# Expert rows in jobs of 256 and 128 in place of slots of 128, with the up matrices copied by unit

**Profiler page.** One profiled execution on the slowest core, in us unless ns is written; L12 is line 12 of the kernel. 1 busy time (PEld: TensorE's weight loads), 2 busy tenths in 40 slices (PEclk: granted clock), 3 DMA queues, 4 the chain that ended last, 5 costly groups with the idle time before them and its releaser, 6 DMA issues.

```text
span 1395.0 us, 37478 instructions
## 1 busy us (share of the span) xinstructions
PE 1358.5 (97%) x13436; PEld 1166.4 (84%) x13436; DVE 929.6 (67%) x2185; ACT 711.9 (51%) x1706; POOL 609.5 (44%) x1146
## 2 busy tenths in 40 slices
PE   7999999999999999999999999999999999999995
PEld 6888888788988888888888899877888888888885
DVE  5888888475355555555555532377888888888764
ACT  4666666313544444444444433344666666666653
POOL 3656656233212122212112110656677877777443
PEclk9999999999999999999999999999999999999998
DMA  5433434362111111111111112541121112111000
GB/s 166 128 115 108 135 115 126 99 201 79 39 39 47 43 43 51 43 43 35 51 39 47 47 48 79 153 146 57 51 59 47 59 58 70 48 55 51 9 10 31
DMA packets 88725, 99.93 MB, mean 72 GB/s; under 512 B 12576, under 2 KB 75808, under 8 KB 88544
## 3 DMA queue, kind: packets, MB, share of 16 engines
q1 hardware_dynamic: 80928, 78.92, 18.1%
q0 software_dynamic: 6240, 17.05, 4.3%
q10 hardware_dynamic: 1376, 1.57, 0.3%
HBM read 63.68 MB, written 33.82 MB: 70 GB/s over the span
## 4 chain that ended last, share of the span: by engine, by line
PE 93%; DVE 2%; issue 2%; ACT 1%; POOL 1%; DVEq 0%; DMA 0%; POOLq 0%; ACTq 0%
PE wa_Y L1202 11%; PE wa_P L1060 11%; PE wa_qv L1060 6%; PE la_E L1655 4%; PE wa_xk L1060 4%; PE la_G L1528 3%; PE wa_Y L450 2%; PE la_E L1769 2%; PE wa_S L1089 2%; PE wa_xk L501 2%; PE la_O L1688 2%; PE wa_S L437 2%; PE la_E L1660 2%; PE wa_qv L510 2%; PE la_O L1528 2%; PE wa_Z L475 2%
## 5 line engine op out<-in xcount | busy, mean ns | idle before, releaser
L1024 POOL COPY slot_idx<-source 128x1 int32<-128x1 int32 x58 | 22.0, 380 | 390.8 <-PE wa_Z L1193 375.7
L1060 PE MATMUL wa_P<-ex_xT,lane_w 128*128 128x128 f32 x1440 | 170.7, 275 | 0.0
L1202 PE MATMUL wa_Y<-w,ex_gT 128*128 x720 | 166.2, 380 | 1.4 <-DVE ex_gT L1274 1.0
L1060 PEld LDWEIGHTS wa_P<-ex_xT,lane_w 128*128 128x128 f32 x1440 | 165.7, 192 | 0.2 <-issue 0.2
L1202 PEld LDWEIGHTS wa_Y<-w,ex_gT 128*128 128x128 f32 x720 | 132.1, 190 | 18.8 <-issue 3.0
L1060 PEld LDWEIGHTS wa_qv<-ex_xT,lane_w 128*128 128x128 f32 x720 | 90.7, 191 | 17.9 <-issue 17.4
L1060 PE MATMUL wa_qv<-ex_xT,lane_w 128*128 128x128 f32 x720 | 103.6, 280 | 0.0
L1272 DVE TENSOR_TENSOR ex_gT<-ex_gT,wa_xk 128x256 f32<-128x256 f32 x60 | 25.1, 418 | 103.6 <-ACT ex_gT L1234 103.6
L1232 ACT ACTIVATE ex_gT<-wa_qv 128x256 f32<-128x256 f32 x60 | 23.1, 384 | 138.1 <-PE wa_qv L1060 138.0
L1056 ACT COPY lane_w<-w 128x1408 f32 x60 | 82.0, 1366 | 6.3 <-issue 1.0
L2131 POOL DMA_INDIRECT la_a<-yg,place x64 | 66.0, 1032 | 42.2 <-DMA yg<-ex_yo 17.6
(11 more groups left out here) (329 smaller groups left out, 3528.2 us busy)
## 6 DMA issues: line engine op xcount, KB each, us to landing
yg<-ex_yo SPq DMA_DIRECT2D x60, 128.0 KB, 1.7
w<-in_w SPq DMA_DIRECT2D x16, 384.0 KB, 4.7
w<-in_w SPq DMA_DIRECT2D x16, 352.0 KB, 3.0
w<-in_w SPq DMA_DIRECT2D x16, 320.0 KB, 4.1
wa_xa<-in_x SPq DMA_DIRECT2D x32, 128.0 KB, 2.2
x<-wa_xo SPq DMA_DIRECT2D x32, 128.0 KB, 1.7
xn<-wa_xn SPq DMA_DIRECT2D x32, 128.0 KB, 2.0
xn1T<-wa_x1T SPq DMA_DIRECT2D x32, 128.0 KB, 2.3
```

The lines of the kernel that those rows point to most:

```text
L1060: o = e.matmul(out, lane_w[:, i % 2, k, at:at + P], B[i % 2]["xT"][:, k, :], start=(k == 0), stop=(k == KC - 1))
L1202: o = e.matmul(yb[:, 0:C], gT[:, k, :], w2[:, bass.ds(KF * y + k, 1), :], start=(k == 0), stop=(k == KF - 1))
```

**Starting point.**

| | before |
|---|---|
| time, median of 3 runs | 1401.42 us |
| span of the profiled execution | 1395.0 us |
| TensorE busy | 1358.5 us (97%) |
| TensorE weight loads | 1166.4 us (84%) |
| VectorE busy | 929.6 us (67%) |
| ScalarE busy | 711.9 us (51%) |
| GpSimd busy | 609.5 us (44%) |
| TensorE busy from 406 to 770 us | 363.2 of 364 us |
| VectorE, ScalarE busy from 406 to 770 us | 206.5, 162.8 us |
| granted TensorE clock | 1.00 up to 880 us, 0.99 after |

**Task.**

```python
x = x + layernorm(attention(layernorm(x)))        # windows of 64, 16 heads
# the experts: E = 8, K = 2, hidden 704
scores = jax.nn.softmax(xt @ gate_w.T, axis=-1)
topk_w, topk_i = jax.lax.top_k(scores, K)
comb = zeros((T, E)).at[arange(T)[:, None], topk_i].add(topk_w)
for e in range(E):
    y = y + comb[:, e:e + 1] * (silu(xt @ w1[e]) * (xt @ w3[e])) @ w2[e]
x = x + layernorm(y + shared_swiglu(xt))
x = x + layernorm(linear_attention(layernorm(x)))
x = x + layernorm(recurrence(layernorm(x)))
```

**Change tried.** The whole rows of the experts are cut into jobs: 26 of 256 rows, then 8 of 128; each job has one expert. The six mixed slots stay. A job has six units: unit u takes the u-th 128 hidden columns of both up matrices, which now lie beside each other in `w13`, and puts both results into one of four PSUM banks. ScalarE and VectorE copy the matrices of a unit (128 x 256 each) into a ring of seven places, five units ahead. The rows' turning, the down products of the job before and the parts of the mixed slots stand between the units. The two down results and the turned rows share a bank per 128 rows. The routing cuts each expert's rows twice (pairs, then ones) ahead of the mixed blocks. GpSimd gathers by the table itself, with no copy of the indices.

```diff
+    BLOCKS = (2 * T + E * (BLOCK - 1)) // BLOCK
     MIXED = -(-E * (SPLIT - 1) // SPLIT)
-    WHOLE = -(-((2 * T + E * (BLOCK - 1)) // BLOCK - E * (SPLIT - 1)) // SPLIT)
+    PAIRS = -(-(BLOCKS - E * (2 * SPLIT - 1)) // (2 * SPLIT))
+    ONES = max(E, -(-(BLOCKS - 2 * SPLIT * PAIRS - MIXED * SPLIT) // SPLIT))
+    WHOLE = 2 * PAIRS + ONES
     SLOTS = WHOLE + MIXED
...
+                full = dst[:, 0:2 * n].rearrange("p (c x n) -> p c x n", x=2, n=P)
+                both = A["w13"].rearrange("(e x k p) n -> e k p x n", x=2, k=KC, p=P)[t // KC, t % KC]
+                return (*((full[:, :, x], both[:, x, 0:n].rearrange("p (c n) -> p c n", n=P)) for x in range(2)),
+                        (dst[:, 2 * n:2 * F].rearrange("p (x n) -> p x n", x=2), both[:, :, n:F]))
...
+        def cut(blocks, per, n, ends):
+            then(e.tensor_copy(bi[:], blocks))
+            then(e.tensor_scalar(bi[:], bi[:], per.bit_length() - 1, None, ALU.logical_shift_right))
+            then(e.tensor_copy(first_row[:], bi[:]))
+            then(e.tensor_tensor_scan(cum[:], K["one_e"], first_row[:], 0.0, ALU.mult, ALU.add))
+            then(e.memset(ends[:, 0:1], 0.0))
+            then(e.tensor_scalar(ends[:, 1:E + 1], cum[:], float(n), None, ALU.min))
+            then(e.tensor_tensor(own_rows[:], ends[:, 1:E + 1], ends[:, 0:E], ALU.subtract))
+            then(e.scalar_tensor_tensor(rest_blk[:], own_rows[:], -float(per), blocks, ALU.mult, ALU.add))
...
+            cut(blk[:], 2 * SPLIT, PAIRS, pair_ends)
+            then(e.tensor_scalar(jump[:], own_rows[:], float(2 * P), None, ALU.mult))
+            then(e.tensor_copy(blk[:], rest_blk[:]))
+            cut(blk[:], SPLIT, ONES, one_ends)
+            then(e.scalar_tensor_tensor(end_rows[:], own_rows[:], float(P), jump[:], ALU.mult, ALU.add))
+            then(e.tensor_copy(own_rows[:], jump[:]))
...
+            then(e.tensor_tensor(past2, rank, bc(end_rows[:], 2, NT), ALU.is_ge))
+            then(e.tensor_tensor(past2, past2, bc(jump2[:], 2, NT), ALU.mult))
...
+        def gpsimd(e, n0, n1):
+            for n in range(n0, n1):
+                for i in slots_of(n):
+                    for m in mixed(i, 0):
+                        if m >= 1:
+                            e.wait_ge(S["mxTp"], m)
+                        e.indirect_dma_start(M["xa"], None, xn1, bass.IndirectOffsetOnAxis(
+                            ap=source[:, SLOTS + m:SLOTS + m + 1], axis=0)).then_inc(S["mxa"], 16)
+                if n >= 1:
+                    e.wait_ge(S["xTp"], n)
+                for q, i in enumerate(slots_of(n)):
+                    e.indirect_dma_start(xa[q][:], None, xn1, bass.IndirectOffsetOnAxis(
+                        ap=source[:, i:i + 1], axis=0)).then_inc(S[f"xa{q}"], 16)
...
-        def fetch(e, i, k, done):
-
-            if i >= 2:
-                e.wait_ge(S["h1"], i - 1)
-            if i == 1:
+        def fetch(e, m, k, done):
+            n, u = divmod(m, UNITS)
+            if n >= JOBS:
+                return
+            if m == AHEAD:
 
                 e.wait_ge(V["yo"], NG)
                 for L in LANES:
                     e.wait_ge(V[f"yst{L}"], 16 * (NG // 2))
-            x = e.value_load(expert[0:1, i:i + 1], min_val=0, max_val=E - 1)
-            dst, src = lane_w[:, i % 2, k:k + 1], w13[:, bass.ds(x, 1), k, :]
+            if m >= RING:
+                e.wait_ge(S["h"], m - RING + 1)
+            x = e.value_load(expert[0:1, n:n + 1], min_val=0, max_val=E - 1)
+            c0, c1 = u * R, min((u + 1) * R, 2 * F)
+            dst, src = lanes[:, m % RING, k:k + 1, 0:c1 - c0], w13[:, bass.ds(x, 1), k, c0:c1]
             (e.tensor_copy(dst, src) if k else e.copy(dst, src)).then_inc(S[done], 1)
...
-                        k, a, b = n % 2, n // 2 * HU, HU + n // 2 * (HU + TAIL)
-                        e.tensor_copy(stage[:, j:j + 1, 0:b - a], w13[:, bass.ds(x, 1), k, a:b])
-                        c = F + TAIL + n // 2 * HU
-                        d = F + TAIL + HU if n < 2 else 2 * F
-                        o = e.tensor_copy(stage[:, j:j + 1, b - a:b - a + d - c], w13[:, bass.ds(x, 1), k, c:d])
+                        c0, c1 = ((0, HALF0), (HALF0, 2 * F))[n // 2]
+                        o = e.tensor_copy(stage[:, j:j + 1, 0:c1 - c0], w13[:, bass.ds(x, 1), n % 2, c0:c1])
...
+        def rows_turned(e, n):
+            for q in range(width(n) // P):
+                e.wait_ge(S[f"xa{q}"], 16 * (n + 1))
+            if n >= 2:
+                e.wait_ge(S["yo"], n - 1)
+            for q in range(width(n) // P):
+                for k in range(KC):
+                    o = e.transpose(yb[q][:, C + k * P:C + (k + 1) * P], xa[q][:, k * P:(k + 1) * P], K["ident"])
+            o.then_inc(S["xTp"], 1)
+        def unit(e, n, u):
+            m, w = UNITS * n + u, width(n)
+            if u == 0:
+                e.wait_ge(S["xT"], n + 1)
+            e.wait_ge(S["wa"], m + 1)
+            e.wait_ge(S["wb"], m + 1)
+            if m >= len(hb):
+                e.wait_ge(S["g"], m - len(hb) + 1)
+            for x in range(2 if u < FULL else 1):
+                for k in range(KC):
+                    o = e.matmul(hb[m % len(hb)][:, x * w:(x + 1) * w], lanes[:, m % RING, k, x * P:(x + 1) * P],
+                                 xT[n % 2][:, k, 0:w], start=(k == 0), stop=(k == KC - 1))
+            o.then_inc(S["h"], 1)
+        def product(e, n):
+            y = e.value_load(expert[0:1, n:n + 1], min_val=0, max_val=E - 1)
+            e.wait_ge(S["g"], UNITS * (n + 1))
+            if n >= 1:
+                e.wait_ge(S["yo"], n)
+            for k in range(KF):
+                for q in range(width(n) // P):
+                    o = e.matmul(yb[q][:, 0:C], gT[n % 2][:, k, q * P:(q + 1) * P], w2[:, bass.ds(KF * y + k, 1), :],
+                                 start=(k == 0), stop=(k == KF - 1))
+            o.then_inc(S["y"], 1)
+        def tensor(e, part):
+            if part == "first":
+                rows_turned(e, 0)
+            if part == "last":
+                product(e, JOBS - 1)
+            for n in range(JOBS if part == "main" else 0):
+                for u in range(UNITS):
+                    unit(e, n, u)
+                    if u == 1 and n >= 1:
+                        product(e, n - 1)
+                    if u == 2:
+                        mixed_products(e, slots_of(n)[0])
+                    if u == 3 and n + 1 < JOBS:
+                        rows_turned(e, n + 1)
+                    if u == UNITS - 1 and n < PAIRS:
+                        mixed_products(e, slots_of(n)[1])
...
+            e.wait_ge(S["pos"], 1)
+            for n in range(JOBS):
+                w = width(n)
+                for u in range(UNITS):
+                    m = UNITS * n + u
+                    src = hb[m % len(hb)]
+                    e.wait_ge(S["h"], m + 1)
+                    if u == 0 and n >= 2:
+                        e.wait_ge(S["y"], n - 1)
+                    if u < FULL:
+                        e.activation(gT[n % 2][:, u, 0:w], src[:, 0:w], ACT.Silu).then_inc(S["si"], 1)
+                    else:
+                        e.activation(gT[n % 2][64:P, u, 0:w], src[0:64, 0:w], ACT.Silu).then_inc(S["si"], 1)
+                    fetch(e, m + AHEAD, 0, "wa")
+                    if u == 1 and n >= 1:
+                        result_copied(e, n - 1)
+                    if u == 2:
+                        mixed_copies(e, slots_of(n)[0])
+                        tables_on_scalar(e, slots_of(n)[0])
+                    if u == 3 and n + 1 < JOBS:
+                        rows_copied(e, n + 1)
+                    if u == UNITS - 1 and n < PAIRS:
+                        mixed_copies(e, slots_of(n)[1])
+                        tables_on_scalar(e, slots_of(n)[1])
...
+            for m in range(AHEAD):
+                fetch(e, m, 1, "wb")
+            for n in range(JOBS):
+                w, g = width(n), gT[n % 2]
+                for u in range(UNITS):
+                    m = UNITS * n + u
+                    src = hb[m % len(hb)]
+                    e.wait_ge(S["si"], m + 1)
+                    if u < FULL:
+                        e.tensor_tensor(g[:, u, 0:w], g[:, u, 0:w], src[:, w:2 * w], ALU.mult).then_inc(S["g"], 1)
+                    else:
+                        e.tensor_tensor(g[0:64, u, 0:w], g[64:P, u, 0:w], src[64:P, 0:w], ALU.mult).then_inc(S["g"], 1)
+                    fetch(e, m + AHEAD, 1, "wb")
+                    for h in slots_of(n)[0:1] if u == 2 else slots_of(n)[1:2] if u == UNITS - 1 else ():
+                        mixed_gates(e, h)
+                        fill(e, h + 1)
+                        tables_on_vector(e, h)
...
```

More of the change, by code:

```diff
@@ L231, in local_and_route @@
     V = semaphores(nc, "sr", "xt0 xt1 xt2 ha hb hc ga gb gT y yo yst0 yst1 w2"
-                             " v e0 e1 x0 x1 pt eq hot token rows mm src idx")
+                             " v e0 e1 x0 x1 pt eq hot token rows mm src")
```

(213 more changed lines are left out.)

211 lines of the change are left out of this document (44 added, 167 removed).

**After the run.** The kernel now needs 0.54% more time.

| | after |
|---|---|
| time, median of 4 runs | 1406.6 us (1405.12 to 1407.69); before beside them 1399.34 us |
| ratio after / before | 1.0054, 95% interval 1.0039 to 1.0069 |
| span of the profiled execution | 1405.0 us |
| TensorE busy, weight loads | 1355.1, 1132.1 us |
| VectorE, ScalarE, GpSimd busy | 923.7, 704.3, 575.3 us |

What follows compares the result with a forecast made beforehand. TensorE was taken as the bound in the expert stage: -8.4 us for wider up products, +2 for routing, +2 for the jobs of 128 sum to -4.4 us. With perhaps 1 to 2 us more back, it predicted 1396 us, range 1387 to 1406.

Steps and rivals of the forecast that it cites:

- Only TensorE's own time, or a wait newly put in front of it, moves the end.: Expert stage, about 340 to 870 us: TensorE is the bound, its products following one another almost without a gap.
- The width of the up products, -8.4 us.: Experts' up products: 256 columns make a pair of slots 9.51 us instead of 9.83, over 26 jobs -8.4 us.
- The routing, +2 us of the 4 us of VectorE.: Routing: about fifteen more small VectorE operations and three wide ones, about 4 us; 2 charged, since TensorE already waits there.
- The jobs of 128, +2 us, and 1 to 2 us back from shorter register loads and waits.: Eight jobs of 128: down products wait for the last gate at mixed fills, +2 us; TensorE's shorter loads may return 1-2.
- The step that failed: Expert jobs: in jobs of 256 a unit gives 1.73 us and four result banks cover a fill; no wait charged there.
- The strongest way to the other side: Small copies make ScalarE or VectorE the bound, 0.5 us a job; routing costs 4 us: 1414 us; slower had 0.17.

**Why the prediction was wrong.**

The main cause of the measured outcome is a stall of 10.7 us at the third job: its rows were gathered only after GpSimd had waited for the first stored result and cleared 85 semaphores. With this gather alone moved ahead of the clears the kernel took 1393.0 us in place of 1406.6, and 0.5% less than before (1399.2 us) instead of 0.5% more. The prediction had said 1396 us, between 1387 and 1406, with 0.56 for faster.

- **"Only TensorE's own time, or a wait newly put in front of it, moves the end."** Right, and the second half is what happened. TensorE's busy time fell by 3.4 us while the span rose by 10 us.
- **The width of the up products, -8.4 us.** Right, though by the prediction's own 0.32 us a job it is 8.3 us. A record of 256 columns takes 216 ns against two of 112 ns: with the gather moved and every up product split again into two of 128 columns, the experts' stage took 8.3 us more and the kernel 8.7 us more (1401.7 us).
- **The routing, +2 us of the 4 us of VectorE.** Right in size. As many idle operations put into the routing of the kernel before made that stage 2.3 us and the kernel 2.8 us longer (interval 0.6 to 3.8 us). The profiled run after lost 3.9 us in this stage; of the rest, 1.6 us go with a lower granted clock at 274 to 278 us (twelve records of 256 columns in 4.07 us, elsewhere 2.59), which the profile with the gather moved has too and the other four do not; that stage took 95.2 us in the two profiles with the same routing and no such fall.
- **The jobs of 128, +2 us, and 1 to 2 us back from shorter register loads and waits.** Too much on both sides, and their sum about right. The waits of TensorE there are 2.2 us, where the kernel before waited for 1.3 us at its down products, so about 1 us is new. Of the 2.2 us only 0.7 us are down products waiting for the last gate, as was said; 1.5 us are up products waiting for copied matrices, which the prediction did not name. With the products narrow again and the gather moved, the whole stage was 0.5 us longer than before, so something like 0.5 us came back; what gave it was not tried. ScalarE's part of a unit was read too low as well: 0.84 us, from a copy of 0.37 us and a load of 0.2 us. In the profile after, the activation took 0.28 us, the gap with the register load 0.36 us and the copy 0.40 us, together 1.04 us beside TensorE's 0.90 us; what else stands in a job of 128 gave ScalarE the time.
- **The step that failed: that nothing else waits in front of TensorE in the jobs, where four result banks and the units' lengths were set against ScalarE and VectorE alone.** GpSimd's program stood in both kernels, and the prediction did not follow it: after the change it is `ex_gpsimd(e, 0, 2)`, the wait for the first store, the clears, `ex_gpsimd(e, 2, JOBS)`. The old order gathered four slots of 128 ahead of the clears and the new one two jobs of 256, the same 512 rows; but the first store, which opens the clears, moved from 351.95 to 364.46 us, since the first result belongs to a job twice as long and is made two units into the next. Behind it come the store's landing (2.1 us), the clears (6.3 us), 0.7 us to the gather's issue and the gather itself (2.7 us to landing, 4.1 us to TensorE's start), while TensorE wanted the rows at 367 us. Before, the same chain ended just in time: the gather behind the clears was issued at 360.92 us and its rows were turned at 363.92 us. With the clears doubled, the wait grew to 16.6 us.
- **The price of the stall beyond its length.** The first products behind the gap ran at a granted clock of 0.50 of full speed, 1.2 GHz: 10.7 us of waiting took 13.6 us of the experts' stage (534.07 against 520.46 us). The Trainium skill, page "TensorE: Matmul & The Clock Gate", section "Part 1: The HAM clock gate", says that TensorE's clock gate leaves the array's clock at 1.2 GHz once the array has been idle and at 2.4 GHz once it has been busy. The trace agrees: 0.50 in the products right behind the 10.7 us gap, with records at twice their step (3.41 us for eight in place of 1.73), and 1.00 from 384 us on.
- **The strongest way to the other side** was named as ScalarE and VectorE becoming the bound in every job. It did not happen: with the gather moved, TensorE was busy for 60.00 of 60 us from 346 to 406 us and for 537.0 of 540 us from 340 to 880 us. The kernel did get slower, by another way.

Without the stall the sum stands: experts -7.7 us (520.46 against 528.20) and routing +2.3 us give -5.4 us, where the prediction summed -4.4 us. The medians differ by 6.2 us (1393.0 against 1399.2), with an interval from 4.3 to 9.4 us. The two profiled runs differ by 3.7 us (1391.3 against 1395.0), as the one with the gather moved also lost 1.6 us at the lower clock in the routing.

**What to carry to other kernels.**

When tiles get larger, follow every engine's program across the first two of them, the one off the critical path too: a first result comes later (here by 12.5 us), and whatever hangs on it (a clear-up, a gather behind it in the same in-order queue) moves along, while the input behind the same number of rows is wanted about as early as before (here at 367 us, and 364 us before). Housekeeping that waits for a result belongs behind the prefetches that need nothing of it. And a stall of TensorE of some microseconds is to be priced with the products at the lower clock behind it.

**What the runs showed of the hardware.**

- A semaphore clear in GpSimd's program takes 0.07 us from one to the next, and 85 in a row 6.3 us; doubled, they delayed the gather behind them by 6.0 us more.
- Halving the number of weight loads gave only the difference of the steps: the 256-column records step at 216 ns, two of 128 columns at 2 x 112 ns.
- From 270 to 275 us TensorE is busy for 3.04 of 5 us in four profiles alike (before, after, gather moved, clears doubled), but the granted clock is 0.92 there after and 1.00 with the clears doubled, and in the next stretch it differs more. The window of 275 to 280 us, of the kernel after and then of the one with the clears doubled:

```profile
275.00:280.00 5.00, 5.00 (x19) 4.18 (x18) 4.62 (x11) 0.59 (x1) 0.00 (x0) 0.74 0.88 263
```

```profile
275.00:280.00 5.00, 5.00 (x24) 4.38 (x24) 4.66 (x11) 1.18 (x2) 0.00 (x0) 1.00 0.89 284
```

The two kernels are the same up to there; one ran at 0.74 and one at 1.00. What decides it was not tried.
